# Local attention on 128-token tiles of two blocks, with scores made in both orientations and eight PSUM banks in common

## What was changed

The local layers work on 128-token tiles of two 64-token blocks (four of 128 and one of 68 tokens per layer). Queries and keys are normalised before they are turned over, both on GpSimd; the sine products move from GpSimd to VectorE, and VectorE reads the projections from PSUM, and the plain copies of them are left out. Scores are made twice: once with queries on partitions, only for the maxima (two banks of four heads, one VectorE reduction each), and once with keys on partitions, the form in which the probabilities weigh the values as they are, with no transposes of them. All of these products are 64x64 pieces of the array, with the two heads of a pair in different row halves and the two blocks in different column halves. The maxima are subtracted in PSUM by a product with diagonal matrices that GpSimd fills, and one exponential covers four heads. A column of ones beside the values gives the sums; VectorE divides the outputs by them, and four transposes turn the outputs over. Values of a tile reach the other partition half by two DMAs inside the chip per tile. Any of the eight banks serves any purpose, by a table, and the feed-forward runs on the groups (0), (1,2), (3), (4) in each layer. The latent part and its tables change only in tile widths, not in what they compute; the bias is added in two parts and the output sent in four.

```diff
+TL, NTL = 128, 5
+WIDTHS = (TL,) * (NTL - 1) + (NQ - TL * (NTL - 1),)
+NX = NTL + NR
...
-KEYS = WIN + T
-FIRST = T - WIN
+KEYS = 2 * WIN
+BLOCKS = TL // WIN
...
-HIDDEN_GROUPS = [[(0, 1), (2, 3), (4,)], [(0, 1), (2, 3), (4,)]]
+HIDDEN_GROUPS = [[(0,), (1, 2), (3,), (4,)]] * DEPTH
...
+LOCAL_AT = dict(
...
+    maxima=(12.70, 19.23, 24.84, 37.31, 41.87, 59.23, 72.34, 78.45, 87.41, 97.15),
+    score=(13.86, 23.68, 27.84, 43.03, 52.19, 63.87, 77.29, 82.53, 88.57, 99.73),
...
+LOCAL_BANK = dict(
...
+    maxima=((7, 0), (3, 4), (2, 3), (7, 6), (2, 3), (3, 0), (3, 5), (4, 7), (7, 1), (6, 4)),
+    score=((1, 6), (4, 1), (4, 2), (4, 0), (1, 3), (1, 4), (0, 3), (4, 7), (3, 2), (3, 7)),
+    weigh=((1, 6), (3, 6), (4, 7), (2, 4), (4, 6), (0, 4), (3, 2), (6, 4), (6, 0), (4, 2)),
...
+        banks = [Bank(ctx, nc, f"bank_{i}", [P, BANK]) for i in range(8)]
...
+            def maxima(t):
+
+                for name in ("qT", "kT"):
+                    use[name, t.n].wait_read(pe)
+                for r in range(2):
+                    use["maxima", t.n, r].wait_free(pe)
+                first = [t.t == 0 and c == 0 for c in range(BLOCKS)]
+                half = [slice(r * WIN, (r + 1) * WIN) for r in range(2)]
+                out = lambda r, b: use["maxima", t.n, r].data[b.start:b.stop, :].rearrange("p (h k) -> p h k", h=PAIRS)
+                for c, b in enumerate(t.blocks):
+                    n, v = b.stop - b.start, 0 if first[c] else 1
+                    for r in range(2):
+                        pe.matmul(out(r, b), eye[half[r], 0:n], g.mask[half[r], v:v + 1, :].to_broadcast([WIN, PAIRS, KEYS]), start=True, stop=False)
+                for p in range(PAIRS):
+                    for c, b in enumerate(t.blocks):
+                        keys = slice(t.own.start + b.start, t.own.start + b.start + KEYS)
+                        for r in range(2):
+                            mm = pe.matmul(out(r, b)[:, p, :], qT[half[r], t.two, p, b], kT[half[r], t.l, p, keys], start=False, stop=(p == PAIRS - 1))
+                            if p == PAIRS - 1 and c == BLOCKS - 1:
+                                mm.then_inc(use["maxima", t.n, r].full, 1)
+
+            def score(t):
+
+
+                for r in range(2):
+                    use["score", t.n, r].wait_free(pe)
+                half = [slice(r * WIN, (r + 1) * WIN) for r in range(2)]
+                grid = lambda r: use["score", t.n, r].data[:, :].rearrange("k (p q) -> k p q", p=PAIRS)
+                for keys in range(BLOCKS):
+                    v = 7 if keys == 1 and t.t == 0 else 5 + keys
+                    for r in range(2):
+                        pe.matmul(grid(r)[half[keys]], eye[half[r], :], g.mask[half[r], v:v + 1, :].to_broadcast([WIN, PAIRS, P]), start=True, stop=False)
+                own = WIN + t.own.start
+                for p in range(PAIRS):
+                    pieces = [(half[0], slice(0, t.w), own), (half[1], t.blocks[0], own - WIN), (half[1], t.blocks[1], own + WIN)]
+                    for rows, b, key in pieces:
+                        for r in range(2):
+                            mm = pe.matmul(grid(r)[rows, p, b], kT[half[r], t.l, p, key:key + WIN], qT[half[r], t.two, p, b], start=False, stop=False)
+                mm.then_inc(score_mm, 1)
+
+            def shift(t, r):
+
+                pe.wait_ge(diag_done, 2 * t.n + r + 1)
+                grid = use["score", t.n, r].data[:, :].rearrange("k (p q) -> k p q", p=PAIRS)
+                for c, b in enumerate(t.blocks):
+                    n = b.stop - b.start
+                    mm = pe.matmul(grid[:, :, b], g.mask[0:t.w, 2 + c, :], diag[0:t.w, t.two, r, :, 0:n], start=False, stop=(c == BLOCKS - 1))
+                mm.then_inc(use["score", t.n, r].full, 1)
+
+            def weigh(t, i):
+                bank = use["weigh", t.n, i]
+                if i == 0:
+                    for r in range(2):
+                        use["score", t.n, r].wait_read(pe)
+                    use["v", t.n].wait_read(pe)
+                    pe.wait_ge(v_moved, 16 * (t.n + 1))
+                    wait(pe, v_passed, 16 * t.moved)
+                bank.wait_free(pe)
+                for n in range(LH // 2):
+                    h = i * LH // 2 + n
+                    for c, b in enumerate(t.blocks):
+                        value = (v_cross, v_own)[c]
+                        mm = pe.matmul(bank.data[b.start:b.stop, n * VW:(n + 1) * VW], probs[:, t.two, h % 2, h // 2, b], value[:, t.slot, h, :],
+                                       start=True, stop=True)
+                mm.then_inc(bank.full, 1)
...
+            def exp(t, r):
+                use["score", t.n, r].wait_full(act)
                 if t.n >= 2:
...
+                    use["weigh", t.n - 2, 1].wait_full(act)
+                act.activation(probs[:, t.two, r, :, 0:t.w], use["score", t.n, r].data[:, :].rearrange("k (p q) -> k p q", p=PAIRS)[:, :, 0:t.w],
+                               ACT.Exp).then_inc(use["score", t.n, r].free, 1)
...
+            def rotate(t, name, i):
+
+
+                bank, rope = use[name, t.n], g.rope_l[0:t.w, t.l, t.t:t.t + 1]
+                bank.wait_read(dve, but=1)
                 if t.n >= 2:
...
+                    use[("qT", "kT")[i], t.n - 2].wait_full(dve)
+                wait(dve, added[i], t.n - 1)
+                heads = bank.data[0:t.w, :].rearrange("p (h d) -> p h d", d=LD)
+                dve.tensor_tensor(rot[0:t.w, t.two, i], heads, rope[:, :, i, :].to_broadcast([t.w, LH, LD]), ALU.mult).then_inc(turned[i], 1)
+                for j in range(2):
+                    to, of = slice(j * half, (j + 1) * half), slice((1 - j) * half, (2 - j) * half)
+                    sin = dve.tensor_tensor(rot_sin[0:t.w, t.two, i, :, to], heads[:, :, of], rope[:, :, 2 + i, to].to_broadcast([t.w, LH, half]), ALU.mult)
+                sin.then_inc(bank.free, 1)
...
+            def maximum(t, r):
+                use["maxima", t.n, r].wait_full(dve)
+                wait(dve, diag_done, 2 * (t.n - 2) + r + 1)
+                dve.tensor_reduce(neg_max[0:t.w, t.two, r, :], use["maxima", t.n, r].data[0:t.w, :].rearrange("p (h k) -> p h k", h=PAIRS),
+                                  AX.X, ALU.max, negate=True).then_inc(use["maxima", t.n, r].free, 1)
+
+            def divide(t, i):
+                bank, heads = use["weigh", t.n, i], slice(i * LH // 2, (i + 1) * LH // 2)
+                o = bank.data[0:t.w, 0:LH // 2 * VW].rearrange("p (h d) -> p h d", d=VW)
+                bank.wait_full(dve)
+                dve.reciprocal(rsum[0:t.w, t.two, heads], o[:, :, LD]).then_inc(rsum_done, 1)
+                dve.wait_ge(rsum_done, 2 * t.n + i + 1)
                 if t.n >= 2:
...
+                    use["oT", t.n - 2].wait_full(dve)
+                dve.tensor_tensor(o_rows[0:t.w, t.two, heads, :], o[:, :, 0:LD], rsum[0:t.w, t.two, heads, None].to_broadcast([t.w, LH // 2, LD]),
+                                  ALU.mult).then_inc(bank.free, 1)
...
+            def add(t, name, i):
+
+                both = flat(rot[0:t.w, t.two, i])
+                pool.wait_ge(turned[i], t.n + 1)
+                use[name, t.n].wait_read(pool)
+                pool.tensor_tensor(both, both, flat(rot_sin[0:t.w, t.two, i]), ALU.add).then_inc(added[i], 1)
+
+            def scale(t, i):
+
+                pool.wait_ge(newton_step, t.n * 3 + 3)
+                pool.wait_ge(added[i], t.n + 1)
+                heads = rot[0:t.w, t.two, i]
+                pool.tensor_tensor(heads, heads, rinv[0:t.w, t.two, i * LH:(i + 1) * LH, None].to_broadcast([t.w, LH, LD]), ALU.mult).then_inc(scaled[i], 1)
+
+            def diagonal(t, r):
+
+                use["maxima", t.n, r].wait_read(pool)
+                if t.n >= 2:
+                    use["score", t.n - 2, r].wait_full(pool)
+                pool.tensor_tensor(diag[0:t.w, t.two, r], eye[0:t.w, None, :].to_broadcast([t.w, PAIRS, WIN]),
+                                   neg_max[0:t.w, t.two, r, :, None].to_broadcast([t.w, PAIRS, WIN]), ALU.mult).then_inc(diag_done, 1)
...
+            def move(t):
+
+
+                use["v", t.n].wait_read(sp)
+                wait(sp, v_moved, 16 * t.n)
+                if t.n >= NV:
+                    use["weigh", t.n - NV, 1].wait_full(sp)
+                sp.dma_start(v_cross[0:WIN, t.slot], v_own[0:WIN, t.slot]).then_inc(v_moved, 16)
```

More of the change, by code:

```diff
@@ L67 @@
 NV = 3
+OWN = [slice(t * TL, t * TL + w) for t, w in enumerate(WIDTHS)]
 EXP_LN = "natural_log_exp_and_others"
@@ L115, in wait_read, with __init__, wait_free, wait_full @@
         eng.wait_ge(self.free, self.turns[key][2] - but)
+class Turn:
+    def __init__(self, bank, readers):
+        self.bank, self.data, self.full, self.free = bank, bank.data, bank.full, bank.free
+        bank.use(self, readers)
+    def wait_free(self, pe):
+        self.bank.wait_free(pe, self)
+    def wait_full(self, eng):
+        self.bank.wait_full(eng, self)
+    def wait_read(self, eng, but=0):
```

(88 more changed lines are left out.)

644 lines of the change are left out of this document (304 added, 340 removed).

## The program it belongs to

```python
def local_attention(q, k, v):          # w = n // 64 windows
    bq = q.reshape(b, h, w, 64, d) * 8.0
    bk, bv = look_around(bk), look_around(bv)       # the window before, and its own
    sim = jnp.einsum('bhwid,bhwjd->bhwij', bq, bk)
    mask = (i < j) | (i > j + 64) | (j == -1)
    attn = softmax(where(mask, -max, sim), axis=-1)
    return jnp.einsum('bhwij,bhwjd->bhwid', attn, bv)

def _layer(x, ...):
    h = shift_token(x)                 # half of the channels come from the token before
    q, k, v = split(h @ wqkv)          # 128 -> 3 x 512
    q = l2norm(q) * qs;  k = l2norm(k) * ks
    q, k = rotary_xpos(q, k)
    x = x + local_attention(q, k, v) @ wo
    h = layernorm(shift_token(x)) * lg + lb
    a, g = split(h @ w1 + b1)          # 2 x 341
    return x + (a * gelu(g)) @ w2 + b2

x = x + ga * latent_attention(modulated layernorm(x))
x = x + gb * (_layer 1 of _layer 0 of (modulated layernorm(x)))
```

## The kernel as it stood

| what | value |
|---|---|
| time, median of 2 runs | 323.67 us (323.63 to 323.71) |
| the profiled execution, its own time | 323.38 us |
| its span on the slowest core | 321.2 us (cores 315.1 to 321.2) |
| TensorE busy (PE) | 285.0 us, 89% |
| VectorE busy (DVE) | 233.6 us, 73% |
| ScalarE busy (ACT) | 189.3 us, 59% |
| GpSimd busy (POOL) | 198.9 us, 62% |

### Profiler output for the unedited kernel

One profiled execution on the slowest core, in us unless ns is written; L12 is line 12 of the kernel. 1 busy time (PEld: TensorE's weight loads), 2 busy tenths in 40 slices (PEclk: granted clock), 3 DMA queues, 4 the chain that ended last, 5 costly groups with the idle time before them and its releaser, 6 DMA issues.

```text
span 321.2 us, 6969 instructions; the slowest of 8 cores (315.1 to 321.2 us)
## 1 busy us (share of the span) xinstructions
PE 285.0 (89%) x2459; PEld 194.0 (60%) x2459; DVE 233.6 (73%) x594; ACT 189.3 (59%) x461; POOL 198.9 (62%) x210
## 2 busy tenths in 40 slices
PE   5499889999999999987689997999899899798885
PEld 4376675445445544673467666766676667676564
DVE  1424967698899894477799886988598798696531
ACT  2245206665576457305487778667867967865633
POOL 8200644979987689409879776677477587675310
PEclk9557967999999999999999999999999999999999
DMA  3993000000000000000000000000000000000000
GB/s 88 224 332 134 14 0 2 1 3 2 2 2 0 2 4 2 2 2 0 0 0 3 1 3 0 2 1 2 1 0 3 2 0 2 1 1 17 0 7 18
DMA packets 3304, 7.07 MB, mean 22 GB/s; under 512 B 443, under 2 KB 2387, under 8 KB 3015
## 3 DMA queue, kind: packets, MB, share of 16 engines
q1 hardware_dynamic: 3271, 6.63, 6.9%
HBM read 6.34 MB, written 0.30 MB: 21 GB/s over the span
## 4 chain that ended last, share of the span: by engine, by line
PE 14%; DVE 14%; ACT 10%; issue 9%; POOL 8%; ACTq 0%; DVEq 0%; POOLq 0%
ACT local_probs L1282 3%; POOL local_probs L1497 3%; POOL local_rot_sin L1474 2%; PE bank_f L1206 2%; DVE local_neg_max L1389 2%; DVE local_exp_bias L1394 2%; DVE local_rot L1347 2%; ACT L1314 2%; POOL local_rot L1480 2%; PE bank_sc L1146 2%; ACT local_gel L1314 1%; PE bank_a L1178 1%; DVE local_rot L1379 1%; PE bank_a L1119 1%; POOL v_mix L1492 1%
## 5 line engine op out<-in xcount | busy, mean ns | idle before, releaser
L1497 POOL TENSOR_TENSOR local_probs<-local_probs,local_rsum 116x360 f32<-116x360 f32 x40 | 37.4, 936 | 42.6 <-DVE local_rsum L1400 42.4
L771 DVE TENSOR_REDUCE max_part<-bank_m 116x1 f32<-116x512 f32 x80 | 52.6, 686 | 9.8 <-PE bank_m L602 9.5
L738 ACT ACTIVATE probs<-bank_s 128x464 f32<-128x464 f32 x80 | 41.6, 557 | 15.3 <-PE bank_s L631 10.3
L1282 ACT ACTIVATE local_probs<-bank_sc,local_exp_bias,local_rinv 116x180 f32<-116x180 f32 x80 | 39.3, 496 | 16.1 <-DVE local_exp_bias L1394 15.9
L926 POOL TENSOR_TENSOR sums<-sums,probs 128x580 f32<-128x580 f32 x28 | 39.6, 1413 | 4.1 <-ACT probs L738 0.5
L602 PE MATMUL bank_m<-k,q 128*116 128x512 f16 x80 | 33.5, 424 | 2.7 <-DVE max_part L771 2.2
L1474 POOL TENSOR_TENSOR local_rot_sin<-local_qk,rope_l 116x256 f32<-116x256 f32 x40 | 33.0, 845 | 0.2 <-ACT local_qk L1247 0.2
L630 PE MATMUL bank_s<-q,k 128*128 128x116 f16 (+1 forms) x128 | 32.3, 296 | 0.0
L926 POOL TENSOR_TENSOR sums<-probs 128x580 f32<-128x580 f32 x16 | 22.6, 1413 | 15.4 <-ACT probs L738 14.3
L631 PE MATMUL bank_s<-q,k 128*128 128x116 f16 (+1 forms) x128 | 32.1, 293 | 0.0
L1146 PE MATMUL bank_sc<-kT,qT 128*116 128x180 f32 x160 | 31.0, 315 | 0.0
(11 more groups left out here) (217 smaller groups left out, 671.2 us busy)
## 6 DMA issues: line engine op xcount, KB each, us to landing
ffn<-in_ffn SPq DMA_DIRECT2D x2, 1668.0 KB
mla_vo<-in_mla_vo SPq DMA_DIRECT2D x1, 644.0 KB, 6.2
rope<-in_rope SPq DMA_DIRECT2D x1, 580.0 KB
early<-in_early SPq DMA_DIRECT2D x1, 321.5 KB, 6.1
x<-in_x_own SPq DMA_DIRECT2D x1, 290.0 KB
mla_qk<-in_mla_qk SPq DMA_DIRECT2D x1, 260.0 KB, 9.2
wmod<-in_wmod SPq DMA_DIRECT2D x1, 256.0 KB, 5.0
out<-x SPq DMA_DIRECT2D x2, 116.0 KB
```

The lines of the kernel that those rows point to most:

```text
L738: act.activation(out, of, ACT.Exp).then_inc(exp_done, 1)
L771: dve.tensor_reduce(max_part[0:T, u % 2, t, j:j + 1], bank_m[(u * MAXIMA + i) % NMB][0:T, :], AX.X, ALU.max, negate=True).then_inc(max_fre ...
L1282: ex = act.activation(probs[:, t.two, i, :], bank.data[0:T, h * KEYS:(h + 1) * KEYS], ACT.Exp, bias=exp_bias[:, t.two, i:i + 1], scale=rin ...
L1497: pool.tensor_tensor(probs[:, t.two, hs, :], probs[:, t.two, hs, :], rsum[:, t.two, hs, None].to_broadcast([T, 2, KEYS]), ALU.mult).then_i ...
```

## Expected

TensorE was taken to decide: its work in the local layers falls from 148 to about 120 us, the layers take about 128 us, a saving of 48. Expected 275 us, range 262 to 293; faster 0.94.

## On the chip

The kernel now needs 12.8% less time.

| | before | after |
|---|---|---|
| time, median | 323.67 us (323.28 to 327.88) | 282.54 us (281.97 to 283.07) |
| the profiled execution's span, slowest core | 321.2 us | 281.2 us |
| local layers, first normalisation to last addition | 142.7 to 318.8: 176 us | 142.6 to 279.1: 136.5 us |

The ratio is 0.872 (95% interval 0.869 to 0.875), a gain of 41.1 us. The local layers give 39.6 us of the gain: they start at the same moment in both traces.

A forecast was written before the change was run, and what follows sets the result against it.

The forecast's parts named there:

- No engine is far behind, so time falls only if all four get less work.: Local layers: TensorE busy 148 us, VectorE 130, ScalarE 118, GpSimd 107 of 170; all four were to get less work.
- Row halves of the array run side by side as column halves do.: TensorE's score products in the local layers: with row halves side by side, both forms cost about 1.4 us each a tile.
- Less for the last tile, of 68 tokens.: TensorE in the local layers: the short tile was to take less than a full tile's about 10 us; no size given.
- About 10 us a tile against 11.5, less for the last: 148 us of TensorE work fall to about 120.: TensorE's products in the local layers: about 10 us a tile against 11.5, busy time from 148 to about 120 us.
- At 85 to 90% use plus a thin start and tail, 128 us.: Local layers' length: TensorE's work at its present use, plus start and tail, gives about 128 us, a saving of 48.
- The other engines.: Busy time in the local layers: ScalarE about -50 us, VectorE about -30 us net, GpSimd about -35 us.
- The other side.: Quadrants run one after another: score forms some 7 us a tile, TensorE 165 us and waits, about 330 us; slower 0.03.

## Review

### Why the prediction was right, and which of its terms were off

**Main cause.** The kernel became 41 us faster (323.67 to 282.54 us), 39.6 of them in the local layers, because the new form of attention let TensorE do its work in 131 us instead of 154, and took enough off the other engines that TensorE hardly waits: 5 us of idle time instead of 22. (Some products only fill waits; without them it is about 127 us of work instead of 147, and 9 us without work instead of 29.) Both halves were needed. With the same products reordered so that the parts of the array work in turn, TensorE was busy 170 us, the other engines as after the change, and the kernel took 321.93 us: the gain was gone. With TensorE's products left as after the change and about VectorE's old load put back as idle sums (137 us busy, 136 before the change), it took 317.6 us. The change also lets every bank serve every purpose, groups the feed-forward anew and has a new table of times. No run varied these alone, so how much of the waits they removed is not shown.

**"No engine is far behind, so time falls only if all four get less work."** Too strong. With the idle sums on VectorE the kernel was still 2.3% faster than before the change (ratio 0.977, 0.966 to 0.987), with VectorE as busy as before it. With idle work on ScalarE and GpSimd instead (117 and 101 us busy, 122 and 113 before the change) it took 302.13 us, over 20 us less than before. What holds is that each relief was worth something: the first load cost 35.1 us, the second 19.6 us. Both were put between the stages of a tile, so these are no exact prices of each relief.

**"Row halves of the array run side by side as column halves do."** This was the assumption on which the whole sum rested; the trace of before showed only column halves. It holds. The prediction put both score forms at about 1.4 us a tile each; they took 1.11 and 1.25 us. With the parts of the array taken in turn they took 2.73 and 3.57 us. For row halves alone, 16 products in both of them took about 1.0 us, and 8 in one took 0.97 us. The Trainium skill, TensorEngine Tiling (Array Packing), Tiling Modes, says that different tiles can load weights and multiply in parallel and lists four tiles of 64 by 64. The trace agrees, with a factor of at least 2.73 / 1.11 = 2.5 here, masks and the start included. Products in different row halves wrote to different PSUM banks in all these runs; whether they must was not tried.

**"Less for the last tile, of 68 tokens."** This step failed, and it is the one that cost most. The last tile's second block is 4 tokens wide, and its maxima and weighing change between pieces 64 and 4 columns wide after every one or two products. They took 3.37 and 3.74 us, against 1.11 and 1.08 us when the narrow piece was widened to 64 columns. In these two stages the smaller tile was the dearer one. With that widening alone the kernel took 272.32 us, so the clause cost 10.2 us. With the pieces left narrow but grouped by width it took 278.24 us, which puts part of the cost on the changes themselves. The same section of the Trainium skill says that changing the tiling mode, not just the tile, drains TensorE, and has 64 by 64 and 64 by 32 as two modes, and 128 by 64 and 128 by 32 (the weighing uses all 128 rows); the runs agree, as the alternation cost 1.41 us more than the grouped order in the weighing of one tile (3.74 against 2.33 us). That the 4-column piece uses the 32-column mode is inferred, no row states it.

**"About 10 us a tile against 11.5, less for the last: 148 us of TensorE work fall to about 120."** Right in size, but by luck. Over the stretch from 151 us to the end they fell from 148.3 to 123.8 us. The terms as given come to about 124 us: ten tiles at 1.5 us less make 15 us, and the two short tiles, in proportion to their width, 9 more (an estimate: 60 of 128 rows of 10 us, twice). The 9 us did not come; in their place the alternation cost 10. Without it the work was 113.0 us (the kernel with the widened piece), so all the rest was over-counted by 7 us against the 120. Some 4 us of that are the score forms (2.36 us a tile instead of 2.8).

**"At 85 to 90% use plus a thin start and tail, 128 us."** This step failed as arithmetic: 120 us at 85 to 90% are 141 to 133, without start and tail. 128 us would have asked for 94% and more. The layers took 136.5 us, at 131.3 / 136.5 = 96% use (the filling products counted). The use was much better than stated, because TensorE hardly waited any more, and the work from 143 us on, start included, was 131 us, more than the 120 reckoned with. So 275 us was forecast and 282.5 came, inside the range, partly because a slip in the division made up for a use set too low.

**The other engines.** ScalarE was forecast to lose 50 us and lost 39 (121.6 to 82.9). Its 20 exponentials took 553 ns each, near the 0.6 us estimated. The miss fits the old side of the sum: the 80 readings of the exponentials' sums last 15.6 us by themselves, but mostly overlap with the exponentials (39.3 us), and both together kept ScalarE busy 42.9 us:

```profile
143.00:319.00 176.00, 42.93 (x160) 1.00 0.01 3
```

With that figure, 10.4 us for the new exponentials, 11.9 us for the plain copies and 5.2 us more of table loads the loss comes to 39 us; with the readings at their full length it comes to 51. VectorE was forecast to lose 30 and lost 40 (135.8 to 95.7), GpSimd 35 and lost 47 (112.9 to 66.4). What the two larger reliefs added to the gain was not measured; that VectorE's counts is shown by the load on it.

**The other side.** The forecast's strongest way to a slower kernel was that the quadrants run in turn: some 7 us a tile for both score forms, 165 us of TensorE work and waits on top, about 330 us. With the products in that order it was 6.3 us a tile and 170 us of work, but under 5 us of waits: 321.93 us, level with the kernel before (ratio 0.998, 0.995 to 1.001). The danger was real; some overlap was left between the parts even in that order, so the run does not show what no overlap at all would cost.

### What to carry to other kernels

Cut small products to pieces of one size, walk them so that neighbours lie in different row and column halves (here with different PSUM banks for different row halves), and give a ragged last piece the full width: computing 60 columns that nobody reads was 10 us cheaper here than leaving them out. When several engines are all 60 to 90% busy, add up each one's work after the change, but divide by the use only once, and take that use from how many waits the others will still cause. Room by busy time is no free room: with VectorE, ScalarE and GpSimd all below 75% of the local layers' time, 47 us of idle work on VectorE cost 35 us, and 81 us of it on ScalarE and GpSimd cost 20.

### What the runs showed of the hardware

Pieces in different row halves and in different column halves of the array run side by side: going round the four parts, the masks and products of one tile's maxima took 1.11 us, part after part 2.73 us.

Changing between pieces 64 and 4 columns wide every two entries cost TensorE's overlap: 0.47 us for each two wide and two narrow entries, against about 0.14 us for four of one width (1.08 us for 32 entries). Grouped by width, the same 32 entries took 2.33 us, the narrow ones no longer than the wide.

The busy times of two kinds of instruction don't add up where they overlap: 80 exponentials of 39.3 us and the 80 readings of their sums of 15.6 us kept ScalarE busy 42.9 us.

VectorE and GpSimd hold each other up. With sums of two SBUF operands added on VectorE only, GpSimd's diagonals of a full tile took a mean of 1088 ns instead of 612 ns:

```profile
L1603 POOL TENSOR_TENSOR local_diag<-mask,local_neg_max 128x256 bf16<-128x256 bf16 x16 | 17.4, 1088 | 26.3 <-DVE local_neg_max L1504 26.3
```

and the VectorE sums themselves took 787 ns each, or 959 ns when GpSimd was loaded too. The Trainium skill, SBUF — State Buffer, SBUF: two separate sides, says that a VectorE operation with two SBUF inputs and a GpSimd operation that reads SBUF take a shared pair of ports in turn, whole instructions at a time. The durations agree; no row shows the ports themselves. Work moved between these two engines is not priced by its own duration alone.
